# Two mixture-of-experts layers on one core: routing and the first slots' up projections move into the turns of the last shared tiles, and unused slots are spread among the used

**Trace summary.** One profiled execution on the slowest core, in us unless ns is written; L12 is line 12 of the kernel. 1 busy time (PEld: TensorE's weight loads), 2 busy tenths in 40 slices (PEclk: granted clock), 3 DMA queues, 4 the chain that ended last, 5 costly groups with the idle time before them and its releaser, 6 DMA issues.

```text
span 1250.2 us, 20764 instructions
## 1 busy us (share of the span) xinstructions
PE 1035.4 (83%) x6015; PEld 951.8 (76%) x6016; DVE 818.6 (65%) x988; ACT 547.5 (44%) x831; POOL 556.8 (45%) x408
## 2 busy tenths in 40 slices
PE   0158799999947998998946999998867999999991
PEld 0057688889837998888935999998756989999981
DVE  7969999993956685657843678764855474322571
ACT  3324555552135463555633454523125465323571
POOL 7646556640036677766650344420023353444321
PEclk9998899999977999999986999999887999999997
DMA  5401111111267555455556111001248597655686
GB/s 188 169 26 43 40 42 47 50 51 51 98 225 189 111 144 91 88 135 156 119 136 223 51 43 51 35 36 50 89 156 232 149 283 184 151 99 86 161 247 169
DMA packets 49843, 146.74 MB, mean 117 GB/s; under 512 B 7248, under 2 KB 7248, under 8 KB 49744
## 3 DMA queue, kind: packets, MB, share of 16 engines
q1 hardware_dynamic: 28368, 93.19, 21.3%
q0 software_dynamic: 21376, 52.44, 21.0%
HBM read 106.02 MB, written 39.58 MB: 116 GB/s over the span
## 4 chain that ended last, share of the span: by engine, by line
PE 39%; DMA 23%; DVE 20%; issue 9%; POOL 6%; ACT 2%; ACTq 1%; SPq 0%; POOLq 0%; DVEq 0%
PE h L1201 7%; PE h L1202 7%; PE h L1203 7%; DMA out_x<-yb,slot_i 6%; DMA out_x<-xacc_raw,slot_i 6%; DVE rec L797 4%; DMA x_d<-xacc_raw,slot_i 4%; PE Y L1221 4%; DMA x_d<-yb,slot_i 4%; PE Y L1217 4%; PE Y L1218 4%; DVE fwd L784 2%; PE XT L1192 2%; PE GT L1209 2%; PE LG L1189 2%
## 5 line engine op out<-in xcount | busy, mean ns | idle before, releaser
L1201 PE MATMUL h<-w_hi,xTh 128*128 128x352 f32 x1112 | 378.8, 341 | 12.2 <-DVE xTl L814 6.4
L1202 PE MATMUL h<-w_lo,xTh 128*128 128x352 f32 x1112 | 365.8, 329 | 0.0
L1203 PE MATMUL h<-w_hi,xTl 128*128 128x352 f32 x1112 | 364.6, 328 | 0.0
L1201 PEld LDWEIGHTS h<-w_hi,xTh 128*128 128x128 f32 x1112 | 216.8, 195 | 16.6 <-DVE xTl L814 8.5
L1202 PEld LDWEIGHTS h<-w_lo,xTh 128*128 128x128 f32 x1112 | 216.7, 195 | 0.0
L1203 PEld LDWEIGHTS h<-w_hi,xTl 128*128 128x128 f32 x1112 | 215.5, 194 | 0.0
L436 POOL DMA_INDIRECT bTs<-base_d,slot_i x84 | 94.0, 1119 | 200.8 <-DVE slot_i L1025 168.2
L1217 PE MATMUL Y<-w_hi,gTh 128*128 128x512 f32 x417 | 166.2, 399 | 19.5 <-ACT gTh L542 17.9
L1218 PE MATMUL Y<-w_lo,gTh 128*128 128x512 f32 x417 | 164.9, 395 | 0.0
L822 DVE TENSOR_TENSOR gTl<-GT,gTh 128x384 fp32r<-128x384 f32 x148 | 81.6, 551 | 125.9 <-ACT gTh L542 125.2
L844 DVE TENSOR_TENSOR w_lo<-xacc_raw,w_hi x60 | 105.2, 1778 | 65.4 <-ACT w_hi L585 63.1
(11 more groups left out here) (170 smaller groups left out, 1628.9 us busy)
## 6 DMA issues: line engine op xcount, KB each, us to landing
xacc_raw<-in_wts SPq DMA_DIRECT2D x60, 704.0 KB, 6.0
xacc_raw<-in_wts SPq DMA_DIRECT2D x30, 768.0 KB, 6.1
kb<-in_kt POOLq DMA_DIRECT2D x32, 256.0 KB, 3.0
base_d<-yb SPq DMA_DIRECT2D x32, 256.0 KB, 2.0
xacc_raw<-in_x SPq DMA_DIRECT2D x16, 256.0 KB, 6.0
x_d<-xacc_raw SPq DMA_DIRECT2D x16, 256.0 KB, 2.4
xacc_raw<-x_d SPq DMA_DIRECT2D x16, 256.0 KB, 9.3
out_x<-xacc_raw SPq DMA_DIRECT2D x16, 256.0 KB, 2.4
```

Source lines behind the costliest of these rows:

```text
L1201: nc.tensor.matmul(ps_[par][:, 0:F], hi, w_hi[:, at:at + F], start=(c == 0), stop=False)
L1202: nc.tensor.matmul(ps_[par][:, 0:F], hi, w_lo[:, at:at + F], start=False, stop=False)
L1203: last = nc.tensor.matmul(ps_[par][:, 0:F], lo, w_hi[:, at:at + F], start=False, stop=(c == C - 1))
```

**Starting point.**

- time, median of 3 runs: 1250.49 us (1246.99 to 1252.15)
- the profiled execution's own time: 1252.26 us
- its span in the profile: 1250.2 us
- TensorE matmul busy: 1035.4 us (83%), mean granted clock 0.941
- VectorE busy: 818.6 us (65%)
- ScalarE busy: 547.5 us (44%)
- GpSimd busy: 556.8 us (45%)
- DMA: 146.74 MB, 117 GB/s in the mean
- chain that ended last: PE 39%, DMA 23%, DVE 20%, issue 9%, POOL 6%

**Computes.**

```python
x = x + _L0_ffn_ref(_L0_cond_ref(x, fside, fside, ...), ...)
x = x + _L1_ffn_ref(_L1_cond_ref(x, fside, fside, ...), ...)

# _ffn_ref (layer 1; layer 0 has sigmoid scores and normalised weights)
scores = softmax(abs(xf @ cls_w.T * silu(xf @ gate_w.T)))
_, idx = top_k(scores + extra_bias, 2)
combine = zeros((T, n_exp)).at[arange(T)[:, None], idx].add(w)   # w from 1 + scores * extra_scale
g = silu(einsum('td,efd->etf', xf, wg))
u = einsum('td,efd->etf', xf, wu)
o = einsum('etf,edf->etd', g * u, wd)
y = einsum('etd,te->td', o, combine)
z = silu(xf @ sg.T) * (xf @ su.T) @ sd.T
return y + z
```

**Modification.** The routing begins one turn earlier and its last steps are put into fewer turns. The first slot's weights are split, and the first three slots' rows transposed and split, within the turns 29 to 31, and the turns 30 and 31 do the up projections of slots 0 and 1 in the place where earlier turns do a shared half's. The second expert's up weights are loaded in turn 30. Unused slots no longer come first: while there are any, every fifth slot is one of them. VectorE gets some small operations for that.

```diff
-        finish_in = {t: 2 * t - 3 for t in range(2, NT - 2)} | {NT - 2: HALVES - 8, NT - 1: HALVES - 8}
+        finish_in = {t: 2 * t - 3 for t in range(2, NT - 3)} | {NT - 3: HALVES - 10, NT - 2: HALVES - 9, NT - 1: HALVES - 9}
+        ROUTE = HALVES - 9
...
 # SyncE
+                    if h == HALVES - 2:
+                        second = sp.value_load(chosen[0:1, 1:2], min_val=0, max_val=E - 1)
+                        for p in UP_PIECES:
+                            sp.wait_ge(dw_lo, W[l] + 2 * NP + p + 1)
+                            load_w(l, second, p, ex_in[l])
                     if h > 0 and h % 2 == 0:
                         store_acc(l, h // 2 - 1)
-                    if h == HALVES - 5:
+                    if h == ROUTE + 3:
...
-                store_acc(l, NT - 1)
-                second = sp.value_load(chosen[0:1, 1:2], min_val=0, max_val=E - 1)
-                for p in range(NP):
+                for p in DOWN_PIECES:
                     sp.wait_ge(dw_lo, W[l] + 2 * NP + p + 1)
                     load_w(l, second, p, ex_in[l])
+                store_acc(l, NT - 1)
 # ScalarE, in a turn (and the same splits leave the place behind the turns)
-                    if h + 2 < HALVES:
-                        silu(h + (U[l] + 2), h % 2)
+                    if h == HALVES - 3:
+                        act.wait_ge(h3_ps, U[l] + HALVES - 1)
+                        for m in range(2 * NP, 2 * NP + UPP):
+                            static_hi(W[l] + m)
+                    if h == HALVES - 2:
+                        split_slot(l, 1, 1)
+                    if h == HALVES - 1:
+                        act.wait_ge(unit_done, U[l] + HALVES - 1)
+                        for m in range(2 * NP + UPP, 3 * NP):
+                            static_hi(W[l] + m)
+                        split_slot(l, 2, 0)
+                        split_w(l, 0, UP_PIECES, changed(0))
+                    silu(h + (U[l] + 2), h % 2)
 # VectorE, place_tables
-                at = tabf[:, DOWNCODE, 0:NS]
+                at, is_used, tmp = tabf[:, DOWNCODE, 0:NS], slot_f[:, 0, 0:NS], slot_f[:, 1, 0:NS]
                 link(nc.vector.tensor_scalar(unused[:, :], ends[:, E - 1:E], -1.0, float(NS), ALU.mult, ALU.add))
-                link(nc.vector.tensor_scalar(at, iota_s[:, 0:NS], unused[:, :], None, ALU.subtract))
+                nc.vector.tensor_scalar(tmp, fifth[:, 0:NS], unused[:, :], None, ALU.is_lt)
+                link(nc.vector.tensor_scalar(at, fifth[:, 0:NS], unused[:, :], None, ALU.min))
+                link(nc.vector.tensor_tensor(at, iota_s[:, 0:NS], at, ALU.subtract))
+                link(nc.vector.scalar_tensor_tensor(tmp, in_fifth[:, 0:NS], 4.0, tmp, ALU.is_equal, ALU.mult))
+                link(nc.vector.tensor_scalar(is_used, at, ends[:, E - 1:E], None, ALU.is_le))
+                link(nc.vector.tensor_tensor(is_used, is_used, tmp, ALU.is_gt))
 # VectorE, place_tokens
+                link(nc.vector.tensor_scalar(pos_i[:, :], pos_i[:, :], 2, None, ALU.logical_shift_right))
+                link(nc.vector.tensor_copy(pos2[:, :], pos_i[:, :]))
+                link(nc.vector.scalar_tensor_tensor(slot_s[:, :], pos2[:, :], unused[:, :], slot_s[:, :], ALU.min, ALU.add))
 # VectorE, in a turn
-                    k = h - (HALVES - 8)
+                    k = h - ROUTE
...
                     if k == 3:
                         place_tokens(l)
+                        mark_rows(l)
                     if k == 4:
-                        mark_rows(l)
+                        mark_slots(l)
                     if k == 5:
-                        mark_slots(l)
-                    if k == 6:
+                        know_slots(l)
+                    if h == HALVES - 3:
                         for m in range(2 * NP, 2 * NP + UPP):
                             static_lo(W[l] + m)
-                        know_slots(l)
+                        split_slot(l, 0, 0)
...
 # VectorE, slot 0
+                    if isinstance(s, int) and s == 0:
+                        add_shared(l, NT - 1)
 # TensorE, in a turn
                     if h + 2 < HALVES:
                         shared_up(h + 2)
-                    if h == HALVES - 6:
+                    else:
+                        s = h + 2 - HALVES
+                        code = load(UPCODE, s)
+                        transpose_slot(l, s + 1, s + 1)
+                        pe.wait_ge(dw_lo, W[l] + 2 * NP + UPP)
+                        slot_up(s, s, code)
+                    if h == ROUTE + 2:
...
-                    if h == HALVES - 2:
+                    if h == ROUTE + 5:
...
+                    if h == HALVES - 3:
+                        pe.wait_ge(routed, l + 1)
+                        transpose_slot(l, 0, 0)
 # TensorE, behind the turns
-                for s in range(2):
-                    transpose_slot(l, s, s)
-                pe.wait_ge(routed, l + 1)
-                pe.wait_ge(dw_lo, W[l] + 2 * NP + UPP)
-                slot_up(0, 0, load(UPCODE, 0))
-                transpose_slot(l, 2, 2)
-                slot_up(1, 1, load(UPCODE, 1))
                 pe.wait_ge(dw_lo, W[l] + 3 * NP)
                 slot_of(0, first=True)
```

More of the change, by code:

```diff
@@ L142, in build @@
         unused = sb("unused", [P, 1])
+        fifth, in_fifth = sb("fifth", [P, SM]), sb("in_fifth", [P, SM])
         slot_w = sb("slot_w", [P, SM])
@@ L230, in build @@
         through[0].append(("fin", 1))
+        for t in range(4, NT):
+            through[2 * (t - 4)].append(("x", t))
         for t in range(2, NT):
             through[finish_in[t]].append(("fin", t))
-        for t in range(4, NT):
-            through[2 * (t - 4)].append(("x", t))
         first_use = {h: sum(len(through[i]) for i in range(-1, h)) for h in through}
@@ L388, in _ @@
             iota(spare1[:, :], [[1, 1]], N + 1, 1)
+            iota(fifth[:, :].rearrange("p (a b) -> p a b", b=5), [[1, SM // 5], [0, 5]])
+            iota(in_fifth[:, :].rearrange("p (a b) -> p a b", b=5), [[0, SM // 5], [1, 5]])
             def clamp(n, par):
@@ L672, in _ @@
                     turn(h)
-                    if h == HALVES - 8:
+                    if h == ROUTE:
                         route(l)
-                    if h == HALVES - 2:
[L677 to L683, removed]
                 u0 = U[l] + 2 * NT
@@ L695, in slot @@
                         split_slot(l, s + 3, 1 - par)
+                    if isinstance(s, int) and s == 0:
+                        split_w(l, 1, UP_PIECES, changed(1))
                     if silu_of:
@@ L965, in place_tables @@
                 nc.vector.tensor_scalar(tabf[:, OTHER, 0:NS], tabf[:, BUF, 0:NS], -float(WC), float(WC), ALU.mult, ALU.add)
-                link(nc.vector.tensor_scalar(rB[:, 0:NS], at, 0.0, None, ALU.is_gt))
                 nc.vector.tensor_scalar(tabf[:, DOWNCODE, 0:NS], order, float(NP - UPP), 1.0, ALU.mult, ALU.add)
@@ L971, in place_tables @@
                     link(nc.vector.scalar_tensor_tensor(tabf[:, r, 0:NS], tabf[:, BUF, 0:NS], float(BUF1), tabf[:, r, 0:NS], ALU.mult, ALU.add))
-                    link(nc.vector.tensor_tensor(tabf[:, r, 0:NS], tabf[:, r, 0:NS], rB[:, 0:NS], ALU.mult))
+                    link(nc.vector.tensor_tensor(tabf[:, r, 0:NS], tabf[:, r, 0:NS], is_used, ALU.mult))
                 link(nc.vector.memset(tabf[:, CHANGED, 0:1], 1.0))
@@ L975, in place_tables @@
                 link(nc.vector.tensor_tensor(ntiles[:, 0:E], ends[:, 0:E], ntiles[:, 0:E], ALU.subtract))
-                link(nc.vector.tensor_scalar(ntiles[:, 0:E], ntiles[:, 0:E], unused[:, :], None, ALU.add))
             def place_tokens(l):
@@ L1052, in _ @@
                 if c == 0:
-                    dve.wait_ge(consts, 12)
+                    dve.wait_ge(consts, 14)
                     nc.vector.tensor_scalar(seg[:, :, :], seg[:, :, :], 1.0, None, ALU.min)
@@ L1077, in turn @@
                 def turn(h):
-                    if h + 1 < HALVES:
-                        gate(h + (U[l] + 1), (h + 1) % 2)
+                    gate(h + (U[l] + 1), (h + 1) % 2)
                     if h > 0 and h % 2 == 0:
@@ L1100, in turn @@
                         place_tokens(l)
+                        mark_rows(l)
                     if k == 4:
-                        mark_rows(l)
+                        mark_slots(l)
                     if k == 5:
-                        mark_slots(l)
-                    if k == 6:
+                        know_slots(l)
+                    if h == HALVES - 3:
                         for m in range(2 * NP, 2 * NP + UPP):
                             static_lo(W[l] + m)
-                        know_slots(l)
+                        split_slot(l, 0, 0)
+                    if h == HALVES - 2:
+                        split_slot(l, 1, 1)
+                    if h == HALVES - 1:
+                        for m in range(2 * NP + UPP, 3 * NP):
+                            static_lo(W[l] + m)
+                        split_slot(l, 2, 0)
```

(42 more changed lines are left out.)

**Forecast.** GpSimd's serial additions into DRAM were taken to bound the kernel, so only its waits for copied slots could shrink: about 10 us in the second layer and 17 us in the first, 27 us off 1250.5 us, giving 1224 us (1200 to 1246).

**Outcome.** New time over old: 1.0274, so slower.

The changed kernel takes 1287.47 us (median of 4 runs, 1282.71 to 1289.18) beside 1251.32 us for the kernel before: a ratio of 1.0274, 95% interval 1.024 to 1.0308. It is 36 us slower; 1224 us had been forecast.

What follows compares the result with a forecast made beforehand.

Steps and rivals of the forecast that it cites:

- this row of additions: GpSimd's slot additions into DRAM, one after the other: in the second layer 943.1 to 1240.5 us, 45 of 6.6 us each.
- the one on the start: First addition can hardly start earlier: it needs the last shared tile stored and slot 0, now used, through TensorE.
- its sum: Savings in GpSimd's waits, about 10 us second layer and 17 us first, allowing for longer transfers: 27 us off 1250.5 us.
- The lead of 25 us: TensorE some 25 us ahead in each layer when the slots begin, as slots 0 and 1's up projections follow without break.
- The saving: Of GpSimd's waits for ScalarE's slot copies, about 10 of 23.7 us go in the second layer, 17 of 38.5 in the first.
- The way to the other side: Routing and slot 0's gather hold TensorE in the last shared turns; first addition 8 us later a layer, about 1266 us; slower: 0.08.

Runs made afterwards that it cites:

- run 64: No run label: after 340 us from layer 1's x load, TensorE "had run 64" high-part matmuls of used slots' up projections, against 59 before the change.

**Why the prediction was wrong.**

The prediction held that in each layer the slots' rows are added into DRAM one transfer after the other, 39 and 45 of them, and that this row of additions sets the end. That was right for layer 0 and only half right for layer 1. With every second addition left out of the kernel before, it took 1230.3 instead of 1251 us; the row of layer 0 became 17.6 us shorter, that of layer 1 only 2.1 us. In layer 1 GpSimd then waited 91.5 us for copied slots, so what comes ahead of the copy would have set nearly the same end.

The step that failed is the one on the start. The prediction said that the first addition "can hardly start earlier", and its sum put a later start at nothing. It had noted that slot 0 becomes a used slot, and gave this no price. The first additions came 20.6 us late in layer 0 and 21.8 us in layer 1. The rows of additions, of which 27 us were to go, got only 4.1 and 2.9 us shorter. Together that is 35.4 us more, and the spans differ by 35.3 us. The main cause is the meeting of the change's two halves: slots 0 and 1 become used slots just where their up projections are moved ahead of the last shared tile. Spreading the unused slots alone cost 6 us, the moves alone gained 6 us, both together cost 36 us; with all the moves kept and slots 0 and 1 left unused, the kernel took 1252.4 us, as before.

A late start alone does not cost its whole length. With the spreading alone the first additions came 24.3 us late in the two layers together, and the rows were 18.7 us shorter; the changed kernel's 42.4 us met only 7.0 us. In layer 1 its row was 10.2 us longer than with the spreading alone; only 2.3 us of that are waits for copied slots (23.3 against 21.0 us), and the cause of the rest stays open.

How the late start comes about is seen in layer 1 of the traces. Slot 1 belongs to the second expert, so TensorE stands 7.25 us for that expert's weights with the last shared down projection and slot 0's own queued behind it. VectorE's product of slot 1 stands ahead of the last tile's addition. The store of that tile leaves at 968.1 us instead of 926.2 us; from the layer's x load this is 294.7 against 269.3 us. The third expert's weights go to the place of the stored tiles and are loaded only then, and ScalarE splits them before it copies slot 0. A late store by itself is not the loss: with slots 0 and 1 left unused, the last store of layer 0 left 15 us later than before, and the first addition came at 373.2 us as before.

Two of the links were broken in runs of their own. With the last shared down projections put first on TensorE and the last tile's addition moved ahead of slot 1's product, the kernel took 1272.9 us; with TensorE's order alone it took 1286.4 us. With slot 0's copy put ahead of the third expert's split, it took 1276.2 us. In both the first additions stayed 13 to 17 us late, behind slot 1's wait for the second expert's weights on TensorE (6.65 and 7.26 us). Each engine did its work in the order in which it is written, and so the wait was passed on: ScalarE's copy began at 980.43 us, behind a split that had waited 6.23 us for weights the copy does not use. The Trainium skill (PSUM — Partial Sum Buffer, Engine vs sequencer instructions) states that the queues of ScalarE, VectorE and GpSimd are strict first-in, first-out. The trace agrees.

The lead of 25 us that TensorE was to have was there at first and did not last. Counted from the x load of layer 1, the first used slot's up projection began after 272.4 instead of 294.3 us. After 340 us TensorE had run 64 of the high-part matmuls of used slots' up projections (8 in a slot), against 59 before the change; after 450 us it was 160 against 188, which is three and a half slots behind. Its busy time in layer 0, before and then after, in two stretches (stretch, its length, the busy time and instructions of PE, PE's weight loads, DVE, ACT and POOL, then granted clock, DMA share and GB/s):

```profile
360.00:400.00 40.00, 22.80 (x113) 21.22 (x113) 23.00 (x25) 21.87 (x32) 18.66 (x15) 0.68 0.82 257
400.00:450.00 50.00, 47.74 (x279) 44.52 (x279) 35.24 (x40) 27.23 (x42) 34.38 (x27) 0.97 0.57 128
```

```profile
360.00:400.00 40.00, 28.60 (x150) 25.71 (x149) 19.32 (x20) 16.35 (x22) 6.71 (x4) 0.87 0.53 174
400.00:450.00 50.00, 38.24 (x213) 34.23 (x211) 31.72 (x35) 25.32 (x40) 35.84 (x27) 0.93 0.64 154
```

It gains 5.8 us of work between 360 and 400 us and loses 9.5 us in the next 50. Its waits for split expert weights went from 1.7 + 1.3 to 15.8 + 9.0 us over the span. The unused slots at the front had not been idle time thrown away: in layer 1 their five additions ran from 943.1 to about 981.6 us, while the second and third experts' weights came in and TensorE did the first used slots.

The saving was argued from GpSimd's waits for a finished copy, 23.7 us in layer 1 and 38.5 us in layer 0, read as part of the rows. Of these, 8.8 and 6.6 us stand ahead of the first addition and are not part of a row. It was taken that the waits would shrink if TensorE is ahead. They grew to 35.4 and 42.9 us; within the rows they went from 14.9 to 23.3 and from 31.9 to 31.1 us. The copy hangs on ScalarE's order and on weights too, not on TensorE alone. Nor did the transfers take longer, as the sum had assumed: without these waits the rows took 271.2 instead of 282.5 us in layer 1, and 243.7 instead of 247.0 us in layer 0.

The way to the other side that the prediction named, a late last shared store and with it a late first addition, was right in what is delayed, but not in the cause or the size. It was put down to the routing on VectorE and to the gather of slot 0, and sized at 8 us a layer. The moves alone, with the same routing, ran at 1247.4 us, and the delay measured 21 us a layer.

What stays open: with every second addition left out the changed kernel is still 21 us slower than the kernel before (1251.2 against 1230.3 us), 14 us of which lie in layer 0. Part of the loss is therefore not a matter of the number of additions, and no run here takes that apart. Nor did a run take away TensorE's wait for the second expert's weights, which is what still holds the start. How much of the gain of the moves alone (0.5%) comes from which move wasn't tried either.

**What to carry to other kernels.**

Where a serial row of transfers sets the end of a stage, book its start and its length apart, and ask of a change first what it puts ahead of the first transfer. Idle-looking slots at a stage's start may be doing useful work: here their additions filled the serial row while the weights landed. Work that is pulled ahead into the tail of the stage before must not bring along waits of its own, since everything written behind it on the same engine inherits them.

**What the runs showed of the hardware.**

An addition of one slot (128 rows of 2 KB) landed in 4.55 us at the least on the chain of waits of the changed kernel, and in 10.11 us where weight loads ran beside it. The kernel lets each of the 84 additions wait for the one before, and so pays the full landing time for each. The Trainium skill (DMA: Bandwidth & Descriptors, Rules for kernel authors) says that nothing holds the bytes between an accumulating transfer's read and its write, and tells the author to wait for the earlier transfer's semaphore. No run here tries it without the wait.

A slot without tokens pays for its addition like any other: those of the five unused slots at the head of layer 1 took 4.65 to 9.94 us each in the kernel before.

```profile
943.15 9.94 DMA out_x<-yb,slot_i
...
953.88 4.65 DMA out_x<-yb,slot_i
```

With the unused slots spread over a layer, and nothing else changed, the rows of additions were 5.6 and 13.1 us shorter, behind first additions that came 9.9 and 14.4 us late.
